# Two graph-convolution rounds of a GNN kernel: the in-degree factor moves from behind the segment scan into the message

## What was changed

The in-degree factor of a whole segment, worked out ahead (forward count plus backward count less one), is multiplied into the message, together with the out-degree factor; the scan's result needs no scaling. ScalarE packs the scan's rows into `u1` (`rows_packed`) and takes the small copies of round 0 (`extract`). The scan's mask goes into PSUM bank 0, one buffer in place of two in SBUF; the turned rows move to bank 2, which they share with the turned `t1`. The lists of all three engines get a new order.

```diff
-        inn = [sb(f"inn_{d}", [P, EC]) for d in range(2)]
+        inn = sb("inn", [P, EC])
-        norm_r = sb("norm_r", [P, EC])
...
-        trz, trd = bank(0), [bank(k) for k in (3, 2, 3)]
+        trz, trd = bank(2), [bank(k) for k in (3, 2, 3)]
+        mask_p = bank(0)
# GpSimd
                     need(pool, S["gc_msg"], r * CH + c - 1)
+                    if r == 0:
+                        need(pool, S["gc_extract"], c - 1)
# TensorE
-            def turn_t1(s):
+            def turn_t1(s, before):
+                if s.dense:
+                    need(pe, S["gc_zTc"], min(before, 2 * CH) if s.fixed else before)
                 turn_dense(s, 1, t1d[s.b], S["d_pre0"])
-            def turn_rows(s):
+            def turn_rows(s, p0):
                 pe.wait_ge(S["gc_z"], s.n)
                 need(pe, S["gc_zTc"], s.n - 1)
+                if p0.dense:
+                    need(pe, S["d_trc1"], p0.n)
...
             def gc_step_second(r, i, j):
-                turn_t1(p0)
+                turn_t1(p0, s.n - 1)
                 turn_t2(p1, s.n - 1)
-                turn_rows(s)
                 multiply_dense(p0, 1, S["d_pre1"])
                 turn_x1(s, p1)
+                turn_rows(s, p0)
                 multiply_dense(p1, 2, S["d_res"])
...
# ScalarE
             def gc_mask(s):
-                need(act, S["gc_agg"], s.n - 2)
-                fill_mask(s.c, s.b, int(REVERSE[s.r]), S["gc_maskF"])
+                need(act, S["gc_agg"], s.n - 1)
+                fill_mask(s.c, mask_p, int(REVERSE[s.r]), S["gc_maskF"])
+            def rows_packed(s):
+                act.wait_ge(S["gc_agg"], s.n)
+                need(act, S["gc_zT"], s.n - 1)
+                act.copy(u1[:, :, :], fj(aggF[s.b])).then_inc(S["gc_z"], 1)
+            def extract(s):
+                cols = bass.ds(s.c * T, T)
+                act.wait_ge(ld["gat"][s.b], 16 * T * (s.h + 1))
+                act.copy(idx_f[:, :, cols], gs[s.b][:, :, D + 1:XW].rearrange("p t k -> p k t"))
+                act.copy(norm_e[:, cols], gs[s.b][:, :, D]).then_inc(S["gc_extract"], 1)
             def gc_step_first(r, i, j):
+                out_square(o)
                 gc_mask(s)
-                out_square(o)
                 dense_neg(p0, 0)
                 x1_squares(s)
                 dense_turned(p1, 2)
                 x1_std(s)
                 out_std(o)
-                rows_turned(s)
+                extract(s)
                 dense_turned(p0, 1)
+                rows_packed(s)
                 gc_relu(p0)
                 dense_turned(s, 0)
+                rows_turned(s)
                 dense_neg(p0, 1)
             def gc_step_second(r, i, j):
                 gc_mask(s)
                 row_squares(p1)
+                dense_neg(p0, 0)
+                x1_squares(s)
+                out_square(o)
+                x1_std(s)
+                dense_turned(p0, 1)
                 row_std(p1)
-                dense_neg(p0, 0)
-                out_square(o)
-                x1_squares(s)
-                x1_std(s)
+                dense_turned(p1, 2)
                 out_std(o)
-                dense_turned(p0, 1)
-                rows_turned(s)
-                dense_turned(p1, 2)
+                rows_packed(s)
                 dense_neg(p0, 1)
                 dense_turned(s, 0)
+                rows_turned(s)
# VectorE
             def message(s):
                 v.wait_ge(ld["gat"][s.b], 16 * T * (s.h + 1))
+                factor = per_edge[:, bass.ds(s.c * T, T)]
                 if s.r == 0:
-                    extract(s)
-                norm = gs[s.b][:, :, D] if s.r == 0 else norm_r[:, bass.ds(s.c * T, T)]
-                v.tensor_copy(norm_p, norm).then_inc(S["gc_norm"], 1)
-                v.wait_ge(S["gc_norm"], s.n)
-                v.tensor_tensor(fj(msgF), gs[s.b][:, :, 0:D], bc(norm_p, D), ALU.mult).then_inc(S["gc_msg"], 1)
+                    v.tensor_tensor(norm_p, gs[s.b][:, :, D], factor, ALU.mult).then_inc(S["gc_norm"], 1)
+                    v.wait_ge(S["gc_norm"], s.n)
+                    factor = norm_p
+                v.tensor_tensor(fj(msgF), gs[s.b][:, :, 0:D], bc(factor, D), ALU.mult).then_inc(S["gc_msg"], 1)
             def add_up(s):
                 v.wait_ge(S["gc_maskF"], s.n)
+                v.wait_ge(S["gc_msg"], s.n)
                 v.wait_ge(S["gc_carry"], s.n)
+                need(v, S["gc_z"], s.n - 2)
-                v.tensor_tensor_scan(aggF[s.b][:, :], maskF[s.b][:, :], msgF[:, :], 0.0, ALU.mult, ALU.add
+                v.tensor_tensor_scan(aggF[s.b][:, :], mask_p, msgF[:, :], 0.0, ALU.mult, ALU.add
-            def rows_in(s):
-                v.wait_ge(S["gc_agg"], s.n)
-                need(v, S["gc_zT"], s.n - 1)
-                v.tensor_tensor(u1[:, :, :], fj(aggF[s.b]), bc(per_edge[:, bass.ds(s.c * T, T)], D), ALU.mult
-                                ).then_inc(S["gc_z"], 1)
             def gc_step_second(r, i, j):
-                message(s)
-                message_carry(s)
                 dense_in(s)
                 make_t2(p1)
                 x1_sum(s)
                 out_residual(o)
+                message_carry(s)
                 x1_subtract(s)
+                message(s)
+                make_t1(p0)
+                row_y(p0)
                 add_up(s)
-                make_t1(p0)
-                row_invert(p1)
-                out_spread(o)
-                rows_in(s)
-                row_scale(p1)
                 x1_invert(s)
-                row_y(p0)
-                out_invert(o)
+                out_spread(o)
                 x1_scale(s)
+                row_invert(p1)
                 row_sum(p0)
+                out_invert(o)
+                row_scale(p1)
                 out_scale(o)
                 row_subtract(p0)
...
# fix, r = 0 and 1
-                    order(v.memset(fsel[:, :, 0:1], 0.0))
-                    order(v.tensor_tensor(fsel[:, :, 1:SL], fmask[d][:, :, 1:SL], chunks(inn[d]), ALU.mult))
-                    order(v.tensor_reduce(fsc[:, 0:1], flat8(fsel), AX, ALU.add))
-                    order(v.tensor_tensor(fz[:, 2, :], carry[:, 0, :], pre[:, 0, :], ALU.add))
-                    v.tensor_scalar(fz[:, 0, :], fz[:, 2, :], fsc[:, 0:1], None, ALU.mult).then_inc(S["fx_z"], 1)
+                    v.tensor_tensor(fz[:, 0, :], carry[:, 0, :], pre[:, 0, :], ALU.add).then_inc(S["fx_z"], 1)
```

More of the change, by code:

```diff
@@ L848, in _ @@
                 turn_t2(p1, s.n - 1)
-                turn_t1(p0)
+                turn_t1(p0, s.n - 1)
+                multiply_dense(p1, 2, S["d_res"])
                 multiply_dense(p0, 1, S["d_pre1"])
-                multiply_dense(p1, 2, S["d_res"])
             def t_turn(l, i, b):
@@ L944, in _, with fill_mask @@
             act.dma_start(tab_h1[EPAD:EPAD + P, :], relu_b[0][:, :]).then_inc(S["consts_stored"], 16)
[L945 to L951, removed]
+            act.wait_ge(S["sqrt_in"], 2)
+            act.activation(te[1][:, :], inn[:, :], ACT.Sqrt).then_inc(S["sqrt_done"], 1)
+            def fill_mask(c, to, d, done):
+                act.copy(to[:, :].rearrange("p (f s) -> p f s", s=SL),
                          mask8f[d][:, bass.ds(c * SL, SL)].unsqueeze(1).broadcast_to([P, D, SL])).then_inc(done, 1)
@@ L1081, in t_mask @@
                 need(act, S["t_hd"], n - 2)
-                fill_mask(c, b, int(REVERSE[2 + l]), S["t_maskF"])
+                fill_mask(c, maskF[b], int(REVERSE[2 + l]), S["t_maskF"])
             tiles = lambda ap: ap.rearrange("p (t e) -> p t e", e=P)
@@ L1331, in _ @@
                 order(v.tensor_copy(carry[:, 0, :], psC[:, 0:D]))
[L1332 to L1335, removed]
+                order(v.tensor_tensor_scan(te[0][:, :] if d else inn[:, :], go[:, :], ones[:, 0:EC], carry[:, 0, 0:1],
+                                           ALU.mult, ALU.add))
+            v.scalar_tensor_tensor(out=inn[:, :], in0=te[0][:, ::-1], scalar=-1.0, in1=inn[:, :], op0=ALU.add, op1=ALU.add
+                                   ).then_inc(S["sqrt_in"], 1)
+            v.wait_ge(S["sqrt_done"], 2)
+            order(v.reciprocal(inn[:, :], te[1][:, :]))
             order(v.scalar_tensor_tensor(out=te[0][:, :], in0=hl[0][1][:, :], scalar=float(NPAD), in1=ef[:, 1, :],
@@ L1519, in out_scale @@
                     ln_spread_out(LS["LB"], o.n, lnb["lnb"], "LB", od[o.b][:, :, :])
[L1521 to L1525, removed]
             def message(s):
                 v.wait_ge(ld["gat"][s.b], 16 * T * (s.h + 1))
+                factor = per_edge[:, bass.ds(s.c * T, T)]
                 if s.r == 0:
-                    extract(s)
-                norm = gs[s.b][:, :, D] if s.r == 0 else norm_r[:, bass.ds(s.c * T, T)]
-                v.tensor_copy(norm_p, norm).then_inc(S["gc_norm"], 1)
-                v.wait_ge(S["gc_norm"], s.n)
-                v.tensor_tensor(fj(msgF), gs[s.b][:, :, 0:D], bc(norm_p, D), ALU.mult).then_inc(S["gc_msg"], 1)
```

(43 more changed lines are left out.)

## The program it belongs to

```python
def _graph_conv(x, src, dst, out_norm_src, in_norm_dst, W, b):
    xn = x * out_norm_src[:, None]
    msg = xn[src]
    agg = segment_sum(msg, dst, num_segments=N_NODES)
    agg = agg * in_norm_dst[:, None]
    return agg @ W + b
...
h = relu(_graph_conv(x, ..., W1, b1))
h = relu(_graph_conv(h, ..., W2, b2))
x = _layernorm(x + h)
x = _layernorm(x + _L1_gnn_ref(x, edge_attr_32, ...))   # three attention layers
```

## Where the time went without the edit

| | |
|---|---|
| median of the timed runs | 4161.87 us |
| profiled execution | 4157.34 us, span 4155.2 us |
| busy, VectorE (DVE) | 3029.5 us, 73% |
| busy, GpSimd (POOL) | 2964.9 us, 71% |
| busy, TensorE (PE) | 2575.4 us, 62% |
| busy, ScalarE (ACT) | 2192.8 us, 53% |
| chain that ended last | POOL 36%, issue 20%, DVE 10%, PE 3% |

### Its profile

How to read it: one execution, slowest core, us unless ns; L and a number is a source line. 1 busy time by engine, 2 the same in 40 slices (tenths; PEclk the granted TensorE clock), 3 DMA queues, 4 the chain that set the end, 5 groups by cost and what they waited for, 6 DMA issues and landing times.

```text
span 4155.2 us, 68614 instructions
## 1 busy us (share of the span) xinstructions
PE 2575.4 (62%) x14011; PEld 2130.8 (51%) x14011; DVE 3029.5 (73%) x7354; ACT 2192.8 (53%) x7136; POOL 2964.9 (71%) x2791
## 2 busy tenths in 40 slices
PE   7994003888867888867677747777644444444442
PEld 2331002777756777756666646767634443434342
DVE  8999023999979999968888778888855555555554
ACT  6883002777758888854444424444434444444443
POOL 8886467777757667637777747777657777777775
PEclk9997555999988888867666656666655555555555
DMA  4448995666656666634444424444422223232221
GB/s 82 79 79 68 73 92 125 211 206 211 199 162 200 196 200 196 199 125 137 129 128 139 129 87 137 138 130 134 120 82 77 84 75 86 75 86 75 80 81 41
DMA packets 528060, 514.52 MB, mean 124 GB/s; under 512 B 276930, under 2 KB 419057, under 8 KB 527986
## 3 DMA queue, kind: packets, MB, share of 16 engines
q1 hardware_dynamic: 338738, 422.65, 33.3%
q0 software_dynamic: 88720, 89.48, 11.6%
q10 hardware_dynamic: 100528, 1.64, 4.2%
HBM read 218.37 MB, written 324.76 MB: 131 GB/s over the span
## 4 chain that ended last, share of the span: by engine, by line
POOL 36%; issue 20%; DVE 10%; PE 3%; DMA 1%; ACT 1%; DVEq 0%; POOLq 0%; SPq 0%; ACTq 0%
POOL gs L592 28%; POOL out L669 9%; DVE ps L1152 1%; DVE degrees_or_dense L1156 1%; PE ps L776 1%; PE ps L768 1%; DVE aux_or_rows L1549 1%; DVE aggF L1543 1%; DVE aux_or_rows L1177 1%; DVE ps L1173 1%; DVE degrees_or_dense L1475 1%; DVE nodes_or_dense L1468 1%; PE ps L760 0%; DMA gs<-tab,gi 0%; PE ps L773 0%
## 5 line engine op out<-in xcount | busy, mean ns | idle before, releaser
L592 POOL DMA_INDIRECT gs<-tab,gi x1176 | 1274.1, 1083 | 387.5 <-issue 372.6
L768 PE MATMUL ps<-ident,gs 128*128 128x128 f32 (+1 forms) x672 | 164.0, 392 | 847.2 <-DMA gs<-tab,gi 847.1
L592 POOL DMA_INDIRECT x1b<-in_x,stage_i x392 | 456.9, 1166 | 199.4 <-issue 129.3
L776 PEld LDWEIGHTS ps<-wpair,degrees_or_dense 128*128 128x128 f32 (+1 forms) x3584 | 552.8, 206 | 65.9 <-issue 9.6
L776 PE MATMUL ps<-wpair,degrees_or_dense 128*128 128x128 f32 (+1 forms) x3584 | 578.6, 296 | 0.0
L768 PEld LDWEIGHTS ps<-ident,gs 128*128 128x128 f32 (+1 forms) x672 | 103.1, 188 | 896.6 <-issue 895.2
L903 ACT ACTIVATE degrees_or_dense<-degrees_or_dense 128x64 f32<-128x64 f32 x1568 | 377.0, 244 | 300.1 <-DVE degrees_or_dense L1798 193.7
L592 POOL DMA_INDIRECT gs<-tab_h,gi x392 | 411.2, 1049 | 172.0 <-issue 113.4
L669 POOL DMA_INDIRECT out<-aux_or_rows,gi x392 | 412.8, 1053 | 132.1 <-issue 118.5
L760 PE MATMUL ps<-wkv,kvin 97*128 97x128 f32 x2352 | 495.3, 396 | 0.9 <-ACT kvin L1089 0.8
L760 PE MATMUL ps<-wqs,hdT 65*128 65x128 f32 x2352 | 484.1, 389 | 12.6 <-ACT hdT L1094 12.4
(11 more groups left out here) (291 smaller groups left out, 5909.8 us busy)
## 6 DMA issues: line engine op xcount, KB each, us to landing
tab<-nodes_or_dense SPq DMA_DIRECT2D x336, 224.0 KB, 2.3
agg_blk<-aggF SPq DMA_DIRECT2D x280, 256.0 KB
hd_blk<-hd SPq DMA_DIRECT2D x168, 256.0 KB
tab<-aux_or_rows SPq DMA_DIRECT2D x168, 224.0 KB
hrow<-tab SPq DMA_DIRECT2D x168, 224.0 KB
ext<-in_x SPq DMA_DIRECT2D x56, 448.0 KB
xin<-in_x SPq DMA_DIRECT2D x112, 224.0 KB
out<-ehots_or_sums_and_output SPq DMA_DIRECT2D x112, 224.0 KB
```

Of the source, the lines that this page charges most:

```text
L592: pool.indirect_dma_start(out=to(c % 2, t)[:, 0:width], out_offset=None, in_=table, in_offset=bass.IndirectOffsetOnAxis(ap=idx[:, c * T + ...
L768: m = pe.transpose(to[0:w * D, t // 2 * P:(t // 2 + 1) * P], tiles(t, w), ident[:, :])
L776: m = pe.matmul(to[:, t * D:t * D + w], lhs[0:w, t // 2 * P:(t // 2 + 1) * P], wpair[k][0:w, 0:w], start=False, stop=t + 2 >= T, skip_grou ...
```

## Measured

The kernel now needs 1.6% less time.

The changed kernel takes 4094.81 us (median of 4 runs, 4089.98 to 4096.41) against 4160.3 us for the kernel before (4 runs beside it): a ratio of 0.9838, 95% interval 0.9821 to 0.9855. The profiled span went from 4155.2 to 4091.9 us.

A forecast was written before the change was run, and what follows sets the result against it. VectorE was taken to pace the second round, GpSimd the first. From 4162 us, 50 came off for second-round steps, 5 for the first round and 3 for the fix-ups: 4104 us, between 4074 and 4136.

The forecast's parts named there:

- the steps of the second round: Second graph-convolution round: VectorE sets the pace, 1.0 us of its 10.2 goes, step about 10.4 to 9.5 us, 50 us less.
- those of the first: First-round steps: GpSimd paces at 9.0 us a step, so removing VectorE work buys almost nothing; 5 us of at most 15.
- the fix-ups: Between rounds: a few small VectorE instructions leave a serial chain, by estimate 3 us for both rounds.
- a risk: Both rounds: ScalarE, nearly full, waits in order; steps about 10.6 us, total about 4260 us, lightly 4180; slower 0.07.
- ScalarE's packing: ScalarE's new copy of the scan's rows in the second round, priced by its mask copy at 0.618 us.
- The forecast total for ScalarE: Second-round step: ScalarE's work rises from 8.4 to about 9.0 us with the copy of the scan's rows.
- GpSimd in the second round: Seven gathers a step, at 1.063 us and about 0.28 us of issue each, need 9.4 us.
- three terms: Second-round work a step: VectorE about 9.2 us, ScalarE about 9.0, GpSimd 9.4; all close together, so 9.5 us expected.
- no effect on the scan: VectorE's scan: its 1.215 us taken as unchanged by a mask in PSUM.
- as a condition: First round: a gain comes only if gathers get shorter because VectorE disturbs them less; 5 us of at most 15.

## Afterwards

### Why the prediction was right in direction and size, and where it missed

The prediction was 4104 us, range 4074 to 4136; measured were 4094.81 us, 65 us less than before, where 58 were forecast. That the sum came so close is in part luck: the steps of the second round gave 44 us in place of 50, those of the first 7 in place of 5, and the fix-ups 11 in place of 3.

**Main cause: less VectorE work in the second round, in an order that lets the step use it.** The prediction said that VectorE sets the pace of the second round, that 1.0 us of its 10.2 us a step goes away, and that 56 steps of 9.5 us would save 50 us. In the traces VectorE's work fell from 10.18 to 9.18 us a step, the step from 10.38 to 9.60 us, and the 56 steps with their fix-up from 625.3 to 574.9 us. With an operation of the removed one's size put back on VectorE (0.969 us), all else as changed, VectorE was busy 398.51 of 400 us, the round took 604.2 us and the kernel 4139.1 us, against 4119.7 us for the changed kernel run again (on the chips of these runs the kernel before takes some 4180 us). By the profiled rounds 29 to 39 of these 50 us are the packing leaving VectorE; by the medians of the whole kernel it is 19 us, and the kernel stays 40 us faster than the one before, so the packing is not the whole gain. With the mask put back into SBUF alone the kernel took 4133.8 us, 14 us more than the changed kernel, and its first round with the fix-up was 18 us longer. The rest, the copy of the edge factor, the new order and the shorter fix-ups, was not taken apart; the new order with the old work was not run.

**Missed: the order counted as nothing in the sum.** It appeared only as a risk, with a chance of 0.07 for slower: ScalarE, nearly full, would wait in order for other engines, which would give some 4180 us if lightly and 4260 us if heavily. The runs show that the order is a condition of the gain. With the old order of all three lists in the second round and the smaller work, the kernel took 4336.1 us, 157 us more than the kernel before on that chip (4179.2 us). With one line of TensorE's list put back, the turn of the packed rows ahead of a ready product, it took 4417.8 us: TensorE waited 2.20 us in a step for rows that ScalarE packs late, and its granted clock over 400 us of the round was 0.56 in place of 0.89. With VectorE's list alone put back it took 4233.1 us: VectorE stood 2.2 us a step for a deviation that ScalarE now makes later. So waiting in order was named as a risk, but it is larger than priced and partly another: TensorE and VectorE stand for results that ScalarE makes late, and TensorE's clock stays low, which the prediction did not have.

**Mis-sized: ScalarE's packing.** It was priced at 0.618 us by ScalarE's mask copy; it takes 1.01 us. The packing reads every eighth float, as VectorE's removed scaling did at 0.966 us; that row was the better price. The forecast total for ScalarE, 9.0 us a step, came out all the same (0.922 x 9.60 = 8.9 us); with the packing at 1.01 us that is luck, as the price alone would have given 9.4 us. VectorE's idle time doubled to 0.42 us a step, so 1.0 us less work gave 0.78 us less time.

**Mis-sized: GpSimd in the second round.** The prediction carried gathers of 1.063 us on, hence 9.4 us a step. They fell to 0.944 us, 7 x (0.944 + 0.30) = 8.7 us a step. The forecast step of 9.5 us leaned on the 9.4 us, the longest of three terms; the 9.60 us that were measured are VectorE's 9.18 us and its idle time, so the step was met in part by luck. With the mask put back into SBUF and all else as changed they were 0.994 us in the first round and 1.004 us in the second. The mask's move, for which the prediction saw no effect on the scan (rightly: 1.215 and 1.206 us), acts on GpSimd.

**Right: the first round is paced by GpSimd.** Five microseconds of at most 15 were forecast for its steps, 7.1 came, though VectorE's share fell from about 95 to 85% of the stretch around 832 us. With 0.97 us a step put back on VectorE the gathers of this round took 501.6 us against 501.0 us. What shortened it were the gathers, as the prediction had it as a condition: their mean fell from 0.975 to 0.944 us, and with the mask in SBUF a step took 9.31 us in place of 8.95.

**Mis-sized: the fix-ups.** Three microseconds were forecast for both, 11 came (28.9 to 24.5 and 44.0 to 37.2 us). The waits for the fixed row fell from 12.66 to 9.11 and from 20.89 to 16.69 us, those for the last stores from 12.24 to 11.34 and from 17.91 to 15.30 us. For the removed instructions the forecast was about right: before the change they take 1.9 us of VectorE's chain in each fix-up (1200.54 to 1202.45 us in the first), the one that replaces them 0.2 us, hence 3.4 us for both. The rest is a shorter drain of the pipeline, which it did not price: from the last gather to the fix-up's first VectorE copy 10.8 us in place of 14.5 in the first round, 24.4 in place of 29.5 in the second (1.2 us of it are lost again to a longer wait for TensorE in the first fix-up). Whether that comes from the order or from VectorE's smaller work was not taken apart.

### What to carry to other kernels

Work that moves from a full engine to another moves the time at which its result exists; check every in-order list that consumes the result, TensorE's first, because here its wait was paid twice, in time and in clock. Price a moved copy by a row with the same access pattern, not by one of the same size. Where GpSimd's indirect DMAs set the pace, look for VectorE instructions with both inputs in SBUF and try one input in PSUM; the runs here show it for the scan alone.

### What the runs showed of the hardware

A VectorE scan with both inputs in SBUF (1.21 us) holds up an indirect gather that begins while it runs: the gather ends 0.75 us after the scan, at up to 1.9 us in place of 0.94 us, unless it begins in the scan's last 0.2 us. A gather that began 0.05 us earlier than the scan is not delayed, and a scan that begins inside a gather is no longer than otherwise (1.215 to 1.217 us). With the scan's mask in PSUM all gathers of both rounds average 0.944 us. The Trainium skill says in SBUF — State Buffer, section "Who interferes with whom", that a VectorE instruction with two SBUF inputs contends with a GpSimd instruction that reads SBUF, and that whoever comes first blocks the other. For a gather that comes second the traces agree, the gathers taking their indices from SBUF; a scan that comes second shows no longer time in them.

TensorE's clock stayed low with a wait that comes back every step: with 2.2 us of wait in front of the packed rows the granted clock over 400 us of the second round was 0.56, and eight products took 2.10 us; with 0.18 us at the same place it was 0.89 and they took 1.19 us. The sum of the waits does not settle it alone: with VectorE's old order TensorE waited 2.4 us a step too, but at three places (1.1, 1.0 and 0.3 us), and its clock was 0.79, in stretches of 50 us between 0.50 and 0.90. The Trainium skill describes a loop whose recurring waits leave the products at the low clock in TensorE: Matmul & The Clock Gate, section "HAM oscillation — how this bites in real kernels". The two runs that differ in one line agree in that, though the waits told of there are for a DMA and longer.

ScalarE's copy of 128x448 floats takes 1.01 us when it reads every eighth float of SBUF, against 0.567 us for an activation of the same size that reads SBUF without such a step (second round of the changed kernel) and 0.550 us for one out of PSUM (first round).
